# First cross-attention of an eight-batch latent model: floor of the key norms by a reduction over pairs, pad rows written once, another order at the end of the batch loop

## Time and profile before

| what | value |
|---|---|
| time, median of 3 runs (lowest, highest) | 543.07 us (541.29, 544.51) |
| the profiled execution: its own time, and its span on the slowest core | 542.51 us, 540.7 us |
| spans of the 8 cores | 531.8 to 540.7 us |
| TensorE matmul busy | 375.0 us, 69% of the span |
| VectorE busy | 352.5 us, 65% |
| ScalarE, GpSimd busy | 194.4 us, 197.4 us |
| on the chain that ended last | TensorE 45%, VectorE 34% |

### The profile page before, as it was taken

How to read it: one execution, slowest core, us unless ns; L and a number is a source line. 1 busy time by engine, 2 the same in 40 slices (tenths; PEclk the granted TensorE clock), 3 DMA queues, 4 the chain that set the end, 5 groups by cost and what they waited for, 6 DMA issues and landing times.

```text
span 540.7 us, 6919 instructions; the slowest of 8 cores (531.8 to 540.7 us)
## 1 busy us (share of the span) xinstructions
PE 375.0 (69%) x2521; PEld 289.6 (54%) x2521; DVE 352.5 (65%) x841; ACT 194.4 (36%) x386; POOL 197.4 (36%) x160
## 2 busy tenths in 40 slices
PE   1979899989532337899967888999965421472367
PEld 0568799987411323568755655678754111462244
DVE  3886789775899956456994623546743499735444
ACT  3542445433107625145532144245632331002322
POOL 5332677668169400023331069724422006200000
PEclk9995899997857566559988699579995575555559
DMA  8663147000300000896000000000009100000000
GB/s 217 166 204 104 49 150 244 2 1 1 89 7 0 2 0 0 294 328 262 2 0 1 0 1 1 2 0 2 1 7 355 78 0 0 0 0 0 1 0 4
DMA packets 5908, 34.84 MB, mean 64 GB/s; under 512 B 1249, under 2 KB 2066, under 8 KB 5106
## 3 DMA queue, kind: packets, MB, share of 16 engines
q1 hardware_dynamic: 5104, 34.26, 19.4%
q10 hardware_dynamic: 770, 0.13, 0.2%
HBM read 34.25 MB, written 0.03 MB: 63 GB/s over the span
## 4 chain that ended last, share of the span: by engine, by line
PE 45%; DVE 34%; ACT 5%; POOL 5%; issue 3%; DVEq 0%; ACTq 0%; POOLq 0%
POOL room L475 3%; PE banks L1522 3%; PE banks L804 3%; DVE room L2387 3%; PE banks L739 3%; DVE room L2384 2%; PE banks L1543 2%; POOL room L469 2%; PE banks L1559 2%; PE banks L1563 2%; PE banks L1544 2%; PE banks L1545 2%; PE banks L1560 2%; PE banks L778 2%; PE banks L1777 1%
## 5 line engine op out<-in xcount | busy, mean ns | idle before, releaser
L1356 POOL TENSOR_TENSOR room<-room 128x768 bf16<-128x768 f32 (+1 forms) x24 | 40.7, 1697 | 119.1 <-ACT room L1395 97.2
L1418 DVE TENSOR_REDUCE room<-banks 128x1 f32<-128x512 f32 x64 | 35.1, 586 | 30.4 <-PE banks L1522 29.8
L1394 ACT ACTIVATE room<-banks 128x768 bf16<-128x768 f32 (+1 forms) x32 | 27.7, 865 | 44.3 <-PE banks L1545 42.8
L475 POOL TENSOR_TENSOR room<-room 128x1792 f32<-128x1792 f32 x7 | 23.5, 3359 | 31.3 <-ACT room L647 31.3
L739 PE MATMUL banks<-room 97*128 97x128 f32 x208 | 29.6, 302 | 4.4 <-ACT room L633 4.4
L1543 PE MATMUL banks<-room,ctxT_hi 97*128 97x256 bf16 x104 | 31.3, 301 | 1.0 <-issue 1.0
L739 PEld LDWEIGHTS banks<-room 97*128 97x128 f32 x208 | 28.2, 215 | 5.9 <-ACT room L633 5.3
L1544 PE MATMUL banks<-room,ctxT_hi 96*128 96x256 bf16 x104 | 31.3, 301 | 0.0
L2298 PE MATMUL banks<-room 128*128 128x64 f32 x52 | 11.6, 423 | 28.2 <-POOL room L2461 21.4
L1545 PE MATMUL banks<-room,ctxT_lo 96*128 96x256 bf16 x104 | 31.1, 299 | 0.0
L1559 PE MATMUL banks<-room,ctx_hi 128*97 128x256 bf16 x104 | 26.9, 291 | 5.8 <-DVE room L1429 5.8
(11 more groups left out here) (553 smaller groups left out, 1002.4 us busy)
## 6 DMA issues: line engine op xcount, KB each, us to landing
room<-in_ctx_rows SPq DMA_DIRECT2D x10, 637.0 KB, 6.5
room<-in_moe SPq DMA_DIRECT2D x1, 6144.0 KB, 28.3
room<-in_ctx_T SPq DMA_DIRECT2D x9, 624.0 KB, 6.3
room<-in_moe SPq DMA_DIRECT2D x1, 4100.0 KB, 17.3
room<-in_l1s SPq DMA_DIRECT2D x1, 2048.0 KB, 9.6
room<-in_l1x SPq DMA_DIRECT2D x1, 1920.0 KB, 9.8
room<-in_l2x SPq DMA_DIRECT2D x1, 1920.0 KB, 32.4
room<-in_moe_b SPq DMA_DIRECT2D x1, 1024.0 KB, 19.3
```

What stands on the lines that cost most here:

```text
L475: p.tensor_tensor(t, t, mrow[:, None, :].to_broadcast([KP, NCH + 1, P]), ALU.subtract).then_inc(f["s_shift"].sem, 1)
L1356: eng.tensor_tensor(pl[k % 3][:, 0:n, :], pf[k % 2][:, 0:n, :], ph[k % 3][:, 0:n, :], ALU.subtract).then_inc(sem, 1)
L1418: v.tensor_reduce(pm[:, u // 4, u % 4:u % 4 + 1], unit_bank(b, u)[:, 0:n], AX.X, ALU.max).then_inc(f["x_red"].sem, 1)
```

```diff
@@ -336,7 +336,7 @@
...
-    floor = [late.take(NCH + 1)[0:KP] for _ in range(3)]
+    pair = [late.take(4 * (NCH + 1)).rearrange("p (c h two) -> p c h two", h=2, two=2)[0:KP] for _ in range(3)]
@@ -347,7 +347,7 @@
...
-    padrow = late.take(KP)[0:1]
+    padrow = late.take(S)[0:1]
@@ -371,7 +371,7 @@
...
-    HALVES = ((0, 6), (6, B))
+    THIRDS = ((0, 4, 0, 1), (4, 6, 5, 4), (6, B, 0, 1))
@@ -441,9 +441,8 @@
...
-            ln(p.memset(floor[i][:, LAT:LAT + 1], 64.0e-16))
-        ln(p.memset(lnfloor, LN_FLOOR))
-        p.memset(padrow[:, 0:S], 0.0).then_inc(f["l0_zero"].sem, 1)
+            ln(p.memset(pair[i][:, LAT, :, 1], 64.0e-16))
+        p.memset(lnfloor, LN_FLOOR).then_inc(f["l0_zero"].sem, 1)
@@ -477,10 +476,16 @@
...
-        for b in range(B - 1):
+        for b in range(B - 3):
...
+        key_fold(B - 2)
+        scaled(B - 2)
+        key_fold(B - 1)
+        shift(B - 3)
+        shift(B - 2)
+        scaled(B - 1)
@@ -512,8 +517,8 @@
...
                 e.wait_ge(f["k_inv"].sem, f["k_inv"](b))
-            ln(v.tensor_reduce(ksum, ksq[b % 2].rearrange("p c (h d) -> p c h d", h=2)[:, :, :, 0:32], AX.X, ALU.add))
-            v.tensor_tensor(ksum, ksum, floor[b % 3][:, :, None].to_broadcast([KP, NCH + 1, 2]), ALU.max).then_inc(f["k_sum"].sem, 1)
+            ln(v.tensor_reduce(pair[b % 3][:, :, :, 0], ksq[b % 2].rearrange("p c (h d) -> p c h d", h=2)[:, :, :, 0:32], AX.X, ALU.add))
+            v.tensor_reduce(ksum, pair[b % 3], AX.X, ALU.max).then_inc(f["k_sum"].sem, 1)
@@ -571,17 +576,22 @@
...
         v.tensor_tensor(t, t, mrow[:, None, :].to_broadcast([KP, NCH + 1, P]), ALU.subtract).then_inc(f["s_last"].sem, 1)
-        g.cosine_keys["dve_squares"](e)
-        for i, (b0, b1) in enumerate(HALVES):
-            if i == 1:
-                g.ffn_prep["dve_maxima"](e)
+        def norm(i):
+            b0, b1, at, az = THIRDS[i]
...
-            ln(v.reciprocal(rz[:, cols], g.ps[:, 1, cols]))
-            v.tensor_tensor(oT[:, cols], g.ps[:, 0, cols], rz[:, cols], ALU.mult).then_inc(f["l0_norm%d" % i].sem, 1)
+            ln(v.reciprocal(rz[:, cols], g.ps[:, az, cols]))
+            v.tensor_tensor(oT[:, cols], g.ps[:, at, cols], rz[:, cols], ALU.mult).then_inc(f["l0_norm%d" % i].sem, 1)
+        norm(0)
+        g.cosine_keys["dve_squares"](e)
+        norm(1)
+        g.ffn_prep["dve_maxima"](e)
+        norm(2)
         g.cosine_keys["dve_rows"](e)
...
-        e.wait_ge(f["l0_y1"].sem, f["l0_y1"](1))
+        e.wait_ge(f["l0_y2"].sem, f["l0_y2"](1))
@@ -612,7 +622,7 @@
...
-            a.activation(floor[b % 3][:, 0:NCH], lnv, ACT.Exp, bias=lnfloor[0:KP, :])
+            a.activation(pair[b % 3][:, 0:NCH, :, 1], lnv[:, :, None].to_broadcast([KP, NCH, 2]), ACT.Exp, bias=lnfloor[0:KP, :])
@@ -679,21 +689,26 @@
...
         deviations(3)
-        for b in range(B):
+        for b in range(B - 2):
             if b + 3 < B:
                 deviations_T(b + 3)
             if b >= 2:
                 sums_out(b - 2)
             if b >= 1:
                 probs(b - 1)
-            if b + 1 < B:
-                inverses(b + 1)
-            if b + 2 < B:
-                for i in range(NKS):
-                    squares(b + 2, i)
+            inverses(b + 1)
+            for i in range(NKS):
+                squares(b + 2, i)
             max_rows(b)
             if b + 4 < B:
                 deviations(b + 4)
+        inverses(B - 1)
+        probs(B - 3)
+        sums_out(B - 4)
+        max_rows(B - 2)
+        sums_out(B - 3)
+        max_rows(B - 1)
+        probs(B - 2)
         probs(B - 1)
         sums_out(B - 2)
         g.cosine_keys["act"](e)
@@ -770,6 +785,7 @@
...
+                t.matmul(slot[1][S:P, LAT - GROUPS[1][0], :], padrow, g.ones[0:1, :], start=True, stop=True)
...
             for i, c in enumerate(GROUPS[j]):
@@ -777,8 +793,7 @@
...
-                    t.matmul(o, latT[:, b, :], wlat[:, b, :], start=True, stop=False)
-                    m = t.matmul(o, padrow, g.ones[0:1, :], start=False, stop=True)
+                    m = t.matmul(o[0:S, :], latT[:, b, 0:S], wlat[:, b, :], start=True, stop=True)
@@ -807,19 +822,19 @@
...
-            b0, b1 = HALVES[i]
+            b0, b1, at, az = THIRDS[i]
...
-                t.matmul(g.ps[r, 0, cols], avT[0:CW, r], O[0:CW][q], start=True, stop=False)
-                t.matmul(g.ps[r, 0, cols], W("WlvT")[:, r], OL[q], start=False, stop=True)
-                m = t.matmul(g.ps[r, 1, cols], zsel[0:CW, :], O[0:CW][q], start=True, stop=True)
+                t.matmul(g.ps[r, at, cols], avT[0:CW, r], O[0:CW][q], start=True, stop=False)
+                t.matmul(g.ps[r, at, cols], W("WlvT")[:, r], OL[q], start=False, stop=True)
+                m = t.matmul(g.ps[r, az, cols], zsel[0:CW, :], O[0:CW][q], start=True, stop=True)
...
-            b0, b1 = HALVES[i]
+            b0, b1, at, az = THIRDS[i]
@@ -829,25 +844,35 @@
...
-        for b in range(B):
+        for b in range(B - 2):
...
-            if b + 1 < B:
+            for j in range(NGS):
+                scores(b + 1, j)
+            max_T(b)
+            keys(b + 2)
+            max_bcast(b)
+            if b == B - 3:
...
-                    scores(b + 1, j)
-            max_T(b)
-            if b + 2 < B:
-                keys(b + 2)
-            max_bcast(b)
+                    scores(B - 1, j)
+                max_T(B - 2)
...
+        max_bcast(B - 2)
+        weighted(B - 3)
+        max_T(B - 1)
+        max_bcast(B - 1)
+        e.wait_ge(f["k_sq"].sem, f["k_sq"](NKS * B))
+        values(0)
+        weighted(B - 2)
...
-        values(0)
+        values(1)
+        out_rows(0)
...
-        out_rows(0)
-        values(1)
...
+        values(2)
+        out_rows(2)
...

```

More of the change, by code:

```diff
@@ L363, in layer_l0_cross @@
               s_mm=NGS * B, s_ready=NGS * B, s_max=B, s_maxT=B, s_mq=B, s_mb=B, s_mrow=B, s_shift=B - 1, s_last=1, s_p=B, o_mm=B, o_sb=B)
-    f = steps(g, f, rows_T="l0_wT l0_latT", products="q_mm q_ss l0_F l0_F_lat l0_o0 l0_y0 l0_o1 l0_y1", dve_step="q_max q_ready l0_F_dve l0_norm0 l0_norm1",
+    f = steps(g, f, rows_T="l0_wT l0_latT", products="q_mm q_ss l0_F l0_F_lat l0_o0 l0_o1 l0_y0 l0_y1 l0_o2 l0_y2", dve_step="q_max q_ready l0_F_dve l0_norm0 l0_norm1 l0_norm2",
               act_step="l0_wsum l0_w_act q_sq q_inv l0_latr l0_F_act")
```

## The result

The changed kernel takes 539.78 us (538.76 to 546.28, 8 runs) where the kernel before, timed beside it, takes 543.29 us (8 runs): ratio 0.9942, 95% interval 0.9919 to 0.9965, and the medians differ by 3.5 us. The forecast was 535.3 us, range 530.5 to 540.5: the direction holds and the time lies near the slow end of the range, but the gain is under half of the 7.8 us expected.

The account below looks back on a forecast made before the run. The prediction took a ring through GpSimd, VectorE, ScalarE and TensorE to set the loop period, with TensorE nearly full. It summed 543.1 - 3.3 (loop) - 4.5 (tail) to about 535.3 us, range 530.5 to 540.5.

Parts of the forecast that it names:

- the ring of engines: Batch loop: shift, fold, key-norm steps, inverses and squares, key products set the period; the pair reduction shortens it by 0.9 us.
- The loop: Loop over batches: period falls to about 10.7 to 10.8 us; about five periods count, 3.3 us off.
- the sum: Whole kernel: 543.1 less 3.3 for the loop and 4.5 for the tail, about 535.3 us.
- the reading that TensorE's own work comes next: Batch loop: with the ring shorter, the period sits at TensorE's remaining work, 11.07 - 0.42, about 10.7 to 10.8 us.
- Why the floor maximum was slow: Batch loop: 1.12 us for 28 elements, two SBUF tiles read, held by GpSimd's stream; pair reduction estimated at 0.25 us.
- The tail: End of the loop: folding first brings last scores and maxima some 3.5 us forward; 4.5 us off in all.
- The clock: End of the loop: clock averaged 0.72; only part of that was expected back, with no separate size.
- The collision that was to lead to 545 us: Loop's end: GpSimd's last scaling delays VectorE's last subtraction, starved TensorE at low clock loses the gains; no separate chance given.
- Later stages shifted as a block: After the loop and its tail: later stages should shift as a block, with no term in the sum.

## Why the prediction was too hopeful

- **Main cause of the small gain: a GpSimd operation that nobody edited became slower.** The new tiles of pairs are 126 words larger than the floor tiles they replace, and the row of maxima behind them moved. GpSimd's subtraction of that row from the scores (the shift, 128x1792) went from 3.36 to 4.01 us in each of its seven batches. It is a link of the ring of engines that sets the loop's period: shift, fold of the squares, VectorE's sums and floor maximum, ScalarE's inverses and squares, TensorE's keys. With the row moved in the old kernel alone, the shift took 4.01 us and the period rose from 11.41 to 12.06 us; with it put back in the changed kernel, 3.36 us and 10.67 us instead of 11.15 us. Where the clock held, the stretch from the first shift to the residual addition took 84.9 us in the changed kernel and 81.3 us with the row put back. These 3.6 us stand beside the 4.3 us by which the gain fell short; they are 1.3 us less on the four cores whose clock fell at the loop's end with the row put back. The times of the whole kernels (ratios to the kernel before 0.9942 and 0.9891, with intervals that overlap) are too scattered to show the difference.
- **The loop: 3.3 us forecast as five periods at 10.7 to 10.8 us.** The step that failed is the unstated one, that the shift keeps its 3.36 us: the sum has no term for it. The ring gained 0.91 us at the floor maximum (1.12 to 0.21) and lost 0.65 us at the shift, net 0.26 us in a period: 11.41 to 11.15. The forecast period was right for the kernel with the row at its old place: 10.67 us measured, with TensorE busy for 10.70 of 10.70 us, so the reading that TensorE's own work comes next was right. The four periods between the first and the fifth shift gained 1.06 us in the mean of the cores, where four such periods were to give 2.6 us.
- **Why the floor maximum was slow: read rightly.** It was held by GpSimd's stream: in the kernel before it took 0.19 us for batch 0, when GpSimd was idle, and 1.12 us in the loop. With only the order at the end changed, the same operation took 1.12 us beside a scaling of 2.27 us and 1.80 us beside a subtraction of 3.36 us, and ended with each. The Trainium skill, "SBUF — State Buffer", section "Who interferes with whom", says that a VectorE instruction with two SBUF inputs contends with a GpSimd instruction that reads SBUF, and that a tensor_reduce never does on this chip. The traces agree: 1.12 us for the two-input maximum and 0.21 us for the reduction beside the same scaling.
- **The tail: 4.5 us forecast, 2.2 us measured** (fifth shift to residual addition, 42.46 to 40.26 us in the mean). The forecast had the last scores and maxima come 3.5 us forward, because the fold of the last batch goes ahead of a shift. They came 2.1 us forward: the inverses they need were ready at 113.64 us, but the scores began at 115.99, since an older weighted sum had to release their buffer first.
- **The step that failed in the tail: the new order was priced as time of its own.** With only the pair reduction and the kept pad rows, and the old order, the stretch took 38.83 us on the one core that kept the full clock; with the new order as well and the row of maxima at its old place, 38.80 us. Against the 40.49 us of the kernel before at full clock, the new order alone took off 0.6 us, the shorter ring alone 1.7 us, and both together 1.7 us, so the two do not add up. The 40.49 and the 38.83 us are of a single core each, and why they do not add up was not followed further.
- **The clock was under-priced.** Only part of it was expected back; in 12 us at the end of the loop, on the slowest core of each, it was 0.72 before and 1.00 after. Between 43.2 us on five cores before and 40.49 us on the one that kept the full clock lie 2.7 us, and 40.26 us in the changed kernel is hardly less. How much of it would come back was a guess, and what decides it stays open: it held on all eight cores of the changed kernel and on all six that count with the new order alone, but on only two of six with the row put back.
- **A term missing from the sum: a new collision at the very end.** Earlier by some microseconds, VectorE's scaling of the next block's key rows now falls beside a GpSimd operation on the mask terms and takes 2.08 instead of 0.87 us, just ahead of the residual addition. With these four operations ahead of the last division the stretch fell from 40.26 to about 39.0 us. This is not to be added to the cost of the slow shift: with the row put back the four took 1.11 us at full clock, so about 1.0 of the 1.5 us gained in this stretch is the collision that the shorter shift avoids.
- **The collision that was to lead to 545 us happened and cost nothing visible.** VectorE's last subtraction ran beside GpSimd's last scaling and took 2.98 instead of 2.03 us. In the chain of waits it does not appear: TensorE was still in the weighted sum before the last one until 128.3 us and in values and output products until 129.9, while the subtraction ended at 126.0 and the exponential behind it at 127.7.
- **Later stages shifted as a block**, as forecast: 398.93 us before, 398.96 us after.
- **What stays open.** Why the clock fell in one kernel's tail and not in the other's was not isolated. About 1 us of the gain lies ahead of the first shift (48.70 to 47.67 us). Other kernels of this study had 48.1 to 49.7 us there, so scatter between executions can explain it as well as the change. How much of the time is the change's there is not shown. Whether the row's own place within four words matters, or its place against the other operand, was not tried.

## What to carry to other kernels

A tile that grows moves all that is allocated behind it: after any change of sizes, compare the mean of every GpSimd operation before and after, also those whose lines did not change, and allocate new tiles last. A small two-input VectorE operation beside a long GpSimd one ended here when the GpSimd one did, so it is priced by that end; a reduction over interleaved pairs got out of it. When work is brought forward, look at what it meets in its new place and which link comes next: here TensorE was 0.7 us away, so no shorter ring could give more than that per period. Price the second part of a change on top of the first: here the new order and the pair reduction each shortened the tail alone, and at full clock the two together gave no more than the reduction.

## What the runs showed of the hardware

- GpSimd's tensor_tensor with a broadcast second operand took 3.36 or 4.01 us for the same 128x1792 words, by where the row of 128 fp32 words starts: fast at 1, 2 and 6 words behind the slow place, slow at 3, 4 and 8. All seven places agree with a period of four words; 5 and 7 were not tried. The Trainium skill, "SBUF — State Buffer", section "Specifications (TRN2)", gives cachelines of 16 bytes, which is the same four words; that they are the mechanism no run here shows.
- VectorE's tensor_tensor on the same two tiles took 2.03 us at both places of the row, and 2.98 us where it ran beside GpSimd's scaling of 2.28 us.
- Four tensor_scalar of 128x128 fp32 on VectorE took 0.87 us, and 2.08 us beside a GpSimd operation of 1.57 us on a single partition.
- The granted clock at the loop's end fell on seven of eight cores before, on core 0 to a mean of 0.66 from 119 to 124 us, behind a wait of TensorE of 1.29 us (118.14 to 119.43), and on none of the changed kernel, though TensorE waited 1.30 us there too (to 117.57). With the row back at its place it fell again on four of six cores. So the new order alone does not keep it up, and one such wait alone does not bring it down; what decides was not found, and it is worth 1.3 to 2.7 us here (38.8 against 40.1 us, 40.5 against 43.2 us).
